# A new global order of steps in a GSA attention + MoE transformer kernel on 8 cores

### Which function is being tuned?

```python
# x: (32, 256, 128)
x = layernorm(x + gsa_attention(x))   # part A: gated slot attention, 8 heads, 64 slots, two scans over time
# part B and M, on each sequence of the batch:
nx  = layernorm(x, ln1)
x2  = x + causal_attention(nx)        # 16 heads of 8, Wqkv, softmax, Wo
nx2 = layernorm(x2, ln2)
gates = top-2 softmax of nx2 @ gate_W # 8 experts
moe = sum_e gates[e] * (gelu(nx2 @ fc1[e].T + b1[e]) @ fc2[e].T + b2[e])   # F = 512, all 8 experts computed
x   = layernorm(x + x2 + moe)
```

### What does the change do?

Only the string `SCHEDULE` changes. All steps of the parts A, B and M are there as before, in another global order; of the warm-up matmuls `W0.w` 20 are left of 48. Before `A0.proj` seven of them stand where twelve stood. `B0.pqk` is now followed by steps of A2 up to `A2.softmax0` before `B0.sc0`; `B1.pqk`, `B2.pqk` and `B3.pqk` have more steps of A3, M0, M1 and B2 behind them before the `sc0` of their batch. The order from the middle of M2 on, left out here, differs little.

```diff
 SCHEDULE = """
-W0.w0 W0.w1 W0.w2 W0.w3 W0.w4 W0.w5 W0.w6 W0.w7 W0.w8 W0.w9 W0.w10 W0.w11 A0.proj A1.proj A0.gf A0.kt A0.pt0 A1.gf
-A1.kt A1.pt0 A0.gp A1.gp A0.y0 A0.y1 A0.pt1 A1.y0 A1.y1 W0.w12 A0.dv A0.yt0 W0.w13 A0.yt1 A0.kty0 A0.kty1 A0.kty2
-A0.ht0 A0.ht1 A1.pt1 A0.ht2 A0.ok0 A0.ok1 A1.dv A1.yt0 A0.softmax0 A0.softmax1 A1.yt1 A1.kty0 W0.w14 A1.kty1 A1.kty2
-W0.w15 A1.ht0 A0.qet0 A0.qet1 A1.ht1 W0.w16 A1.ht2 A0.r0 A0.r1 A1.ok0 A1.ok1 A1.softmax0 A0.ov0 A0.ov1 W0.w17
-A1.softmax1 A0.og W0.w18 A1.qet0 A1.qet1 A1.r0 W0.w19 A1.r1 W0.w20 A1.ov0 A0.ot W0.w21 A0.pr A0.x1 A2.proj A1.ov1
-A1.og A2.gf A2.kt A2.pt0 A1.ot A2.gp A1.pr W0.w22 A2.y0 W0.w23 W0.w24 W0.w25 W0.w26 W0.w27 W0.w28 A1.x1 W0.w29 B0.x1c
-A2.y1 W0.w30 A2.pt1 W0.w31 W0.w32 W0.w33 W0.w34 W0.w35 W0.w36 W0.w37 B0.nht B0.pqk A2.dv W0.w38 W0.w39 A2.yt0 A2.yt1
-W0.w40 A2.kty0 A2.kty1 A2.kty2 W0.w41 A2.ht0 B0.sc0 B0.sc1 A2.ht1 A2.ht2 W0.w42 B0.sc2 W0.w43 B0.sc3 B0.sc4 A2.ok0
-A2.ok1 B0.sc5 B0.sc6 B0.sc7 W0.w44 W0.w45 B0.sc8 B0.sc9 A2.softmax0 A2.softmax1 B0.sc10 B0.sc11 A2.qet0 A2.qet1 W0.w46
-A2.r0 W0.w47 B0.mt A2.r1 A2.ov0 A2.ov1 B0.s0 B0.s1 A2.og B0.s2 B0.s3 B0.s4 B0.av0 B0.s5 B0.s6 A2.ot B0.s7 B0.s8 B0.av1
-A2.pr A2.x1 B0.s9 A3.proj B0.s10 B0.av2 B0.s11 B0.av3 B0.tr0 B0.tr1 B0.at B0.pr2 A3.gf A3.kt B0.nh2 A3.pt0 B0.lg A3.gp
-B0.gate B0.gt B1.x1c M0.up0 M0.up1 A3.y0 A3.y1 A3.pt1 B1.nht M0.up2 B1.pqk A3.dv M0.gelu0 A3.yt0 M0.up3 M0.up4 A3.yt1
-A3.kty0 A3.kty1 A3.kty2 A3.ht0 A3.ht1 A3.ht2 M0.gelu1 M0.up5 B1.sc0 A3.ok0 B1.sc1 B1.sc2 B1.sc3 A3.ok1 A3.softmax0
-B1.sc4 A3.softmax1 A3.qet0 M0.up6 B1.sc5 B1.sc6 A3.qet1 B1.sc7 A3.r0 A3.r1 B1.sc8 M0.up7 B1.sc9 B1.sc10 B1.sc11 A3.ov0
-M0.up8 M0.up9 A3.ov1 M0.gelu2 B1.mt M0.up10 M0.up11 M0.gelu3 M0.gelu4 M0.up12 M0.gelu5 B1.s0 M0.up13 B1.s1 M0.up14
-M0.up15 B1.s2 B1.s3 B1.s4 B1.av0 B1.s5 B1.s6 B1.s7 B1.s8 B1.av1 B1.s9 B1.s10 B1.av2 B1.s11 A3.og A3.ot B1.av3 M0.gelu6
-M0.b2 M0.down0 B1.tr0 M0.gelu7 M0.down1 B1.tr1 A3.pr M0.down2 B1.at B1.pr2 M0.down3 M0.down4 B1.nh2 M0.down5 B1.lg
-M0.down6 A3.x1 M0.down7 M0.down8 B1.gate M0.down9 M0.down10 B1.gt B2.x1c M0.down11 M0.down12 B2.nht M0.down13 B3.x1c
-B2.pqk M0.down14 M0.down15 B3.nht M0.end0 M1.up0 M1.up1 M1.up2 B2.sc0 M1.gelu0 M1.up3 B2.sc1 M1.up4 M1.gelu1 M0.end1
-M1.up5 B2.sc2 B2.sc3 M1.up6 B2.sc4 B2.sc5 M1.up7 M1.up8 M1.up9 M1.gelu2 M1.up10 M1.up11 M1.gelu3 M1.gelu4 M1.up12
-B2.sc6 B2.sc7 B2.sc8 B2.sc9 B2.sc10 B2.sc11 M1.gelu5 M1.up13 M1.up14 B2.mt M1.up15 B3.pqk M1.gelu6 B2.s0 B2.s1 M1.b2
-M1.down0 B2.s2 B2.s3 B2.s4 B2.av0 B2.s5 B3.sc0 M1.gelu7 B3.sc1 B3.sc2 B3.sc3 B2.s6 M1.down1 B3.sc4 B2.s7 M1.down2
-B2.s8 M1.down3 M1.down4 B3.sc5 M1.down5 B3.sc6 B3.sc7 B3.sc8 B2.av1 B3.sc9 B3.sc10 B2.s9 B2.s10 B2.av2 B2.s11 M1.down6
-B3.sc11 B2.av3 M1.down7 M1.down8 B2.tr0 B2.tr1 M1.down9 B3.mt M1.down10 M1.down11 M1.down12 B2.at B3.s0 B3.s1 B2.pr2
-B3.s2 B3.s3 M1.down13 M1.down14 B3.s4 B3.av0 B3.s5 B2.nh2 M1.down15 M1.end0 B3.s6 B2.lg B3.s7 M1.end1 M2.up0 M2.up1
-B3.s8 B3.av1 B3.s9 B3.s10 B3.av2 B3.s11 B2.gate M2.up2 M2.gelu0 M2.up3 B3.av3 M2.up4 M2.gelu1 M2.up5 M2.up6 M2.up7
-M2.up8 M2.up9 M2.gelu2 M2.up10 M2.up11 M2.gelu3 M2.gelu4 M2.up12 M2.gelu5 M2.up13 B2.gt M2.up14 M2.up15 M2.gelu6
...
+W0.w0 W0.w1 W0.w2 W0.w3 W0.w4 W0.w5 W0.w6 A0.proj A1.proj A0.gf A0.kt A0.pt0 A1.gf A0.gp A1.kt A1.pt0 A1.gp W0.w7
+W0.w8 A0.y0 A0.y1 A0.pt1 A0.dv A1.y0 A1.y1 A0.yt0 A0.yt1 A0.kty0 A0.kty1 A0.kty2 A0.ht0 W0.w9 W0.w10 A0.ht1 A1.pt1
+A0.ht2 A0.ok0 A0.ok1 A1.dv A1.yt0 A1.yt1 A1.kty0 A0.softmax0 W0.w11 A1.kty1 A1.kty2 A0.softmax1 A0.qet0 W0.w12 A0.qet1
+A1.ht0 A1.ht1 A1.ht2 A0.r0 A0.r1 A1.ok0 A1.ok1 A1.softmax0 A1.softmax1 A0.ov0 A0.ov1 A0.og A1.qet0 A1.qet1 W0.w13
+A1.r0 A0.ot W0.w14 A1.r1 A1.ov0 A0.pr A0.x1 A2.proj A1.ov1 A2.gf A1.og A2.kt A2.pt0 A1.ot A1.pr A2.gp A1.x1 B0.x1c
+B0.nht A2.y0 A2.y1 A2.pt1 B0.pqk W0.w15 W0.w16 A2.dv A2.yt0 A2.yt1 A2.kty0 A2.kty1 A2.kty2 A2.ht0 A2.ht1 A2.ht2 A2.ok0
+A2.ok1 A2.softmax0 B0.sc0 B0.sc1 B0.sc2 B0.sc3 B0.sc4 B0.sc5 B0.sc6 B0.sc7 B0.sc8 B0.sc9 B0.sc10 A2.softmax1 A2.qet0
+B0.sc11 W0.w17 A2.qet1 A2.r0 B0.mt A2.r1 W0.w18 A2.ov0 W0.w19 A2.ov1 B0.s0 B0.s1 B0.s2 B0.s3 A2.og B0.s4 B0.av0 B0.s5
+A2.ot B0.s6 B0.s7 A2.pr B0.s8 A2.x1 B0.av1 B0.s9 B0.s10 B0.av2 B0.s11 A3.proj B0.av3 B0.tr0 B0.tr1 B0.at A3.gf A3.kt
+B0.pr2 A3.pt0 B0.nh2 B0.lg A3.gp B0.gate B0.gt B1.x1c M0.up0 M0.up1 B1.nht A3.y0 A3.y1 A3.pt1 B1.pqk A3.dv A3.yt0
+M0.up2 A3.yt1 A3.kty0 A3.kty1 A3.kty2 A3.ht0 A3.ht1 M0.gelu0 M0.up3 M0.up4 M0.gelu1 A3.ht2 A3.ok0 M0.up5 A3.ok1 M0.up6
+M0.up7 A3.softmax0 A3.softmax1 A3.qet0 B1.sc0 A3.qet1 M0.up8 B1.sc1 B1.sc2 B1.sc3 B1.sc4 B1.sc5 B1.sc6 B1.sc7 M0.up9
+M0.gelu2 B1.sc8 B1.sc9 B1.sc10 B1.sc11 A3.r0 M0.up10 M0.up11 B1.mt A3.r1 M0.gelu3 M0.gelu4 A3.ov0 M0.up12 M0.gelu5
+M0.up13 B1.s0 B1.s1 M0.up14 M0.up15 B1.s2 B1.s3 A3.ov1 B1.s4 B1.av0 B1.s5 B1.s6 B1.s7 A3.og B1.s8 B1.av1 B1.s9 B1.s10
+B1.av2 B1.s11 A3.ot B1.av3 M0.gelu6 M0.b2 M0.down0 B1.tr0 B1.tr1 M0.gelu7 M0.down1 B1.at M0.down2 B1.pr2 M0.down3
+M0.down4 B1.nh2 M0.down5 B1.lg M0.down6 A3.pr M0.down7 M0.down8 B1.gate M0.down9 M0.down10 B1.gt B2.x1c M0.down11
+M0.down12 B2.nht A3.x1 B3.x1c M0.down13 B2.pqk M0.down14 M0.down15 B3.nht M1.up0 M0.end0 M1.up1 M1.up2 M1.gelu0 M1.up3
+M1.up4 M1.gelu1 M1.up5 M1.up6 M1.up7 M1.up8 M1.up9 B2.sc0 B2.sc1 B2.sc2 B2.sc3 B2.sc4 M1.gelu2 B2.sc5 B2.sc6 B2.sc7
+B2.sc8 B2.sc9 B2.sc10 B2.sc11 M1.up10 M1.up11 B2.mt B3.pqk M1.gelu3 M1.gelu4 M1.up12 M1.gelu5 B2.s0 B2.s1 M1.up13
+M1.up14 B2.s2 M1.up15 B2.s3 B2.s4 B2.av0 B2.s5 B2.s6 M0.end1 M1.gelu6 M1.b2 M1.down0 B2.s7 M1.gelu7 M1.down1 M1.down2
+M1.down3 M1.down4 M1.down5 B2.s8 B2.av1 B3.sc0 B3.sc1 B3.sc2 B2.s9 B3.sc3 B3.sc4 B2.s10 B2.av2 B3.sc5 B3.sc6 B3.sc7
+B2.s11 M1.down6 B3.sc8 B3.sc9 B3.sc10 M1.down7 B3.sc11 B2.av3 M1.down8 M1.down9 B2.tr0 B3.mt M1.down10 B2.tr1
+M1.down11 B2.at M1.down12 B2.pr2 B3.s0 M1.down13 B3.s1 B3.s2 M1.down14 B3.s3 B3.s4 B3.av0 B2.nh2 M1.down15 M1.end0
+B3.s5 B2.lg B3.s6 M2.up0 M2.up1 M1.end1 B3.s7 B3.s8 B2.gate M2.up2 M2.gelu0 M2.up3 B3.av1 B3.s9 B3.s10 M2.up4 M2.gelu1
+M2.up5 B3.av2 M2.up6 M2.up7 B3.s11 M2.up8 M2.up9 M2.gelu2 M2.up10 M2.up11 M2.gelu3 M2.gelu4 B3.av3 M2.up12 M2.gelu5
...
```

More of the change, by code:

```diff
@@ L91 @@
-B3.s8 B3.av1 B3.s9 B3.s10 B3.av2 B3.s11 B2.gate M2.up2 M2.gelu0 M2.up3 B3.av3 M2.up4 M2.gelu1 M2.up5 M2.up6 M2.up7
-M2.up8 M2.up9 M2.gelu2 M2.up10 M2.up11 M2.gelu3 M2.gelu4 M2.up12 M2.gelu5 M2.up13 B2.gt M2.up14 M2.up15 M2.gelu6
-B3.tr0 B3.tr1 M2.b2 M2.down0 B3.at M2.gelu7 M2.down1 M2.down2 M2.down3 M2.down4 M2.down5 M2.down6 B3.pr2 M2.down7
-M2.down8 B3.nh2 M2.down9 M2.down10 B3.lg M2.down11 M2.down12 M2.down13 B3.gate M2.down14 M2.down15 M2.end0 M3.up0
-M3.up1 M3.up2 M3.gelu0 M3.up3 M3.up4 M3.gelu1 M3.up5 M3.up6 M3.up7 M2.end1 M3.up8 M3.up9 M3.gelu2 B3.gt M3.up10
@@ L96 @@
-M3.up11 M3.gelu3 M3.gelu4 M3.up12 M3.gelu5 M3.up13 M3.up14 M3.up15 M3.gelu6 M3.b2 M3.down0 M3.gelu7 M3.down1 M3.down2
-M3.down3 M3.down4 M3.down5 M3.down6 M3.down7 M3.down8 M3.down9 M3.down10 M3.down11 M3.down12 M3.down13 M3.down14
-M3.down15 M3.end0 M3.end1
+W0.w0 W0.w1 W0.w2 W0.w3 W0.w4 W0.w5 W0.w6 A0.proj A1.proj A0.gf A0.kt A0.pt0 A1.gf A0.gp A1.kt A1.pt0 A1.gp W0.w7
+W0.w8 A0.y0 A0.y1 A0.pt1 A0.dv A1.y0 A1.y1 A0.yt0 A0.yt1 A0.kty0 A0.kty1 A0.kty2 A0.ht0 W0.w9 W0.w10 A0.ht1 A1.pt1
+A0.ht2 A0.ok0 A0.ok1 A1.dv A1.yt0 A1.yt1 A1.kty0 A0.softmax0 W0.w11 A1.kty1 A1.kty2 A0.softmax1 A0.qet0 W0.w12 A0.qet1
@@ new lines @@
+B3.s5 B2.lg B3.s6 M2.up0 M2.up1 M1.end1 B3.s7 B3.s8 B2.gate M2.up2 M2.gelu0 M2.up3 B3.av1 B3.s9 B3.s10 M2.up4 M2.gelu1
+M2.up5 B3.av2 M2.up6 M2.up7 B3.s11 M2.up8 M2.up9 M2.gelu2 M2.up10 M2.up11 M2.gelu3 M2.gelu4 B3.av3 M2.up12 M2.gelu5
+M2.up13 B2.gt M2.up14 M2.up15 B3.tr0 B3.tr1 M2.gelu6 M2.b2 M2.down0 M2.gelu7 M2.down1 M2.down2 B3.at M2.down3 M2.down4
+M2.down5 M2.down6 B3.pr2 M2.down7 M2.down8 B3.nh2 M2.down9 M2.down10 B3.lg M2.down11 M2.down12 M2.down13 B3.gate
+M2.down14 M2.down15 M2.end0 M3.up0 M3.up1 M3.up2 M3.gelu0 M3.up3 M3.up4 M3.gelu1 M3.up5 M2.end1 M3.up6 M3.up7 M3.up8
@@ L99 @@
+M3.up9 M3.gelu2 B3.gt M3.up10 M3.up11 M3.gelu3 M3.gelu4 M3.up12 M3.gelu5 M3.up13 M3.up14 M3.up15 M3.gelu6 M3.b2
+M3.down0 M3.gelu7 M3.down1 M3.down2 M3.down3 M3.down4 M3.down5 M3.down6 M3.down7 M3.down8 M3.down9 M3.down10 M3.down11
+M3.down12 M3.down13 M3.down14 M3.down15 M3.end0 M3.end1
 """
```

### What did one profiled run look like?

The page is one execution under the profiler, slowest core; times in us unless marked ns, Lnnn a source line. Parts: engine busy times, 40 slices in busy tenths (PEclk is TensorE's granted clock), DMA queues, the critical chain, the costliest instruction groups (busy, mean ns, idle before and its releaser), DMA issues.

```text
span 444.5 us, 7123 instructions; the slowest of 8 cores (434.3 to 444.5 us)
## 1 busy us (share of the span) xinstructions
PE 341.5 (77%) x2900; PEld 262.7 (59%) x2900; DVE 257.3 (58%) x693; ACT 144.6 (33%) x194; POOL 86.9 (20%) x127
## 2 busy tenths in 40 slices
PE   4849898788167996673889888478719999988995
PEld 4526676557145753362567677355518886787685
DVE  0443796545249334675596366849905657857843
ACT  1574211441002254423035730113341247322410
POOL 2655234732002123211110210800000010000000
PEclk9968999868658689687789989879967999999998
DMA  7000000009710000006000000420050000000000
GB/s 188 19 1 0 2 2 3 24 1 256 174 28 0 5 13 1 0 14 57 1 4 2 1 1 0 51 22 12 14 59 1 1 4 14 0 1 1 13 0 13
DMA packets 11101, 11.20 MB, mean 25 GB/s; under 512 B 892, under 2 KB 10300, under 8 KB 10812
## 3 DMA queue, kind: packets, MB, share of 16 engines
q1 hardware_dynamic: 11068, 10.74, 12.2%
HBM read 6.97 MB, written 0.52 MB: 17 GB/s over the span
## 4 chain that ended last, share of the span: by engine, by line
PE 48%; DVE 23%; DMA 8%; SPq 8%; ACT 5%; POOL 4%; issue 3%; POOLq 0%; DVEq 0%; ACTq 0%
PE ps L504 46%; DMA Qst_attn<-parts_attn 5%; DVE hx L1194 5%; SPq L474 4%; SPq L472 4%; DVE nmax_attn L1103 3%; DMA arena<-arena 2%; DMA k_proj<-in_k_proj 1%; ACT pT_attn L1320 1%; DVE arena L938 1%; DVE arena L982 1%; POOL arena L1446 1%; POOL fc2s L1446 1%; DVE arena L981 1%; DMA Qst_attn<-mT_attn 1%
## 5 line engine op out<-in xcount | busy, mean ns | idle before, releaser
L504 PE MATMUL ps<-arena 64*64 64x64 f32 (+11 forms) x890 | 57.0, 265 | 13.5 <-DMA arena<-arena 9.1
L1194 DVE TENSOR_SCALAR hx<-ps,fc1bs 128x256 f32<-128x256 f32 x128 | 55.1, 478 | 17.4 <-PE ps L504 17.2
L504 PE MATMUL ps<-fc2s,hx 128*128 128x128 f32 x512 | 64.2, 282 | 0.0
L504 PEld LDWEIGHTS ps<-fc2s,hx 128*128 128x128 f32 x512 | 61.9, 198 | 0.4 <-issue 0.2
L504 PEld LDWEIGHTS ps<-arena 64*64 64x64 f32 (+5 forms) x890 | 40.1, 149 | 26.5 <-issue 10.8
L504 PE MATMUL ps<-nx2T_attn,fc1s 128*128 128x256 f32 x192 | 52.8, 418 | 1.8 <-DVE hx L1194 1.2
L1353 ACT ACTIVATE hx<-hx 128x1024 f32<-128x1024 f32 x32 | 33.6, 1055 | 34.3 <-DVE hx L1194 34.2
L504 PEld LDWEIGHTS ps<-nx2T_attn,fc1s 128*128 128x128 f32 x192 | 37.2, 207 | 11.2 <-DVE hx L1194 5.5
L1206 DVE SCALAR_TENSOR_TENSOR acc<-ps,gatesm,acc 128x128 f32<-128x128 f32 x64 | 21.8, 348 | 31.4 <-PE ps L504 31.1
L1103 DVE TENSOR_REDUCE nmax_attn<-ps 128x2 f32<-128x512 f32 (+1 forms) x36 | 23.0, 681 | 22.6 <-PE ps L504 22.6
L504 PE MATMUL ps<-Kst_attn,Qst_attn 96*128 96x128 bf16 (+1 forms) x96 | 15.3, 274 | 26.3 <-DMA Qst_attn<-parts_attn 23.5
(11 more groups left out here) (312 smaller groups left out, 551.5 us busy)
## 6 DMA issues: line engine op xcount, KB each, us to landing
fc1s<-in_fc SPq DMA_DIRECT2D x1, 2048.0 KB, 9.8
fc2s<-in_fc SPq DMA_DIRECT2D x1, 2048.0 KB, 16.2
Qst_attn<-parts_attn SPq DMA_DIRECT2D x18, 64.0 KB
Kst_attn<-parts_attn SPq DMA_DIRECT2D x18, 64.0 KB
arena<-arena SPq DMA_DIRECT2D x12, 64.0 KB
k_gates<-in_k_gates SPq DMA_DIRECT2D x1, 517.0 KB, 6.3
out_dram<-xo SPq DMA_DIRECT2D x4, 128.0 KB, 1.8
arena<-in_x_T SPq DMA_DIRECT2D x3, 128.0 KB, 2.0
```

The lines of the kernel that those rows point to most:

```text
L504: return nc.tensor.matmul(o, l, r, start=start, stop=stop, skip_group_check=onto)
L1194: last = V.tensor_scalar(hx[:, e, f, :], bank[6 + (u + 1) % 2][:, k * N:(k + 1) * N], fc1bs[:, e * FC + f:e * FC + f + 1], None, ALU.add)
```

### How fast was the old version?

| | |
|---|---|
| time, median of 3 runs | 444.1 us (lowest 443.48) |
| the profiled execution, its own time | 446.26 us |
| its span on the slowest core (core 4) | 444.5 us |
| spans of the cores | 434.3 to 444.5 us |
| mean granted TensorE clock of core 4 | 0.878 |
| TensorE matmul busy | 341.5 us (77%) |
| VectorE busy | 257.3 us (58%) |
| ScalarE, GpSimd busy | 144.6 us (33%), 86.9 us (20%) |
| chain that ended last | PE 48%, DVE 23%, DMA 8%, SyncE queue 8%, ACT 5%, POOL 4% |

### Did it help?

Change in run time: -9.4%.

The new order takes 402.25 us (median of 4, 401.35 to 404.14) against 444.65 us for the kernel before beside it: ratio 0.906, 95% interval 0.900 to 0.912, so about 42 us less. The forecast was 421 us with a range of 407 to 436.

What follows compares the result with a forecast made beforehand. TensorE, in order, was taken to be held at four first-score stops, 35.1 us idle. 444.1 - 23 (stops filled) - 1 (warm-ups) + 1 (lower clock, as the reflection names it) = 421 us, range 407 to 436.

Steps and rivals of the forecast that it cites:

- TensorE's stops before the first scores bound the kernel there: At B0.sc0 to B3.sc0 in-order TensorE waits for copies of stacked queries and keys, idle 35.1 us together.
- Independent work exists for all four stops, and VectorE has room: Between each batch's projection and first scores: steps of A2, A3, experts, B2 fill in; VectorE busy 2.9 of 12 us.
- I take 6 us at B0, 4 at B1, 6 at B2 and 7 at B3, 23 in all: Recovered at the four first-score stops, from idle windows of 9.5, 8.0, 8.5 and 9.1 us.
- A lower granted clock after thinner stretches may eat about 1 us: Behind stretches thinned of work: 1 us lost; the forecast sum has + 1, which the prediction's text does not explain.
- The discounts for the moved work being a chain of two engines and for the expert weights in transfer: At the four stops: TensorE-VectorE chains and weights delaying B0 copies prevent full recovery; 23 of 35.1 us taken.
- The warm-ups taken out give about 1 us: 28 matmuls, 10.8 us of TensorE, mostly fill idle time; five at the start save 1.9 us, half given away.
- The way to the other side: Early attention's clock falls, batched scores wait for VectorE's maxima: gain lost, about 442 us; within 2% 0.13, slower 0.04.

### Why was the forecast right in direction and too small?

The main cause of the 42 us: in the old order TensorE, which takes its steps in the order of the list, stood before the first score matmul of each batch until the copies of its queries and keys had landed, 32.6 us in all, and ran at a granted clock of about 0.5 for some 5 us behind the three longer stops. The new order puts independent work there; the waits fell to 2.5 us. With only the four first-score steps moved back up in the new order, 28.4 us of waiting returned, and a core that ran at its usual clock took 430.3 us on average in place of 398.0; in the old order such a core takes 436.7.

Point by point:

- **TensorE's stops before the first scores bound the kernel there.** Right. One such stop of 6.6 us put back into the new order made it 10 to 11 us slower.
- **Independent work exists for all four stops, and VectorE has room.** Right. The copy waits fell by 30.1 us, and all of TensorE's idle time by 29.4, so the moved work brought almost no new waiting on balance. VectorE was busy 257 us in both kernels, and the part behind the last copies took 86.5 us before and 86.9 after.
- **"I take 6 us at B0, 4 at B1, 6 at B2 and 7 at B3, 23 in all" (the first scores of the four batches).** Mis-sized, for a measured 29.4 us of idle time. The stops were read from windows of idle time. In the one around B0 the stop goes on past its end: it was 14.1 us long and lost 11.5. In the one of B2, 266 to 288 us, 6.3 of the 8.5 idle us were a wait for VectorE's normalisation of the next sequence, of which the new order keeps 5.1; the stop at B2 itself was 2.6 us. B1 lost its 6.8 us and B3 its 8.9. By stretches TensorE's idle time fell by 9.1 us around B0 (6 forecast), 8.2 around B1 (4 forecast) and 12.2 around B2 and B3 together. There 13 were forecast, which came near by luck, one too high and one too low. The discounts for the moved work being a chain of two engines and for the expert weights in transfer were too large: TensorE's waits for VectorE did grow, from 43.2 to 50.8 us, but those for ScalarE shrank from 10.7 to 3.6.
- **"A lower granted clock after thinner stretches may eat about 1 us."** Wrong in sign, and the larger miss. The stops themselves had held the clock down: between the first unit of M0 and B2's projection the granted clock rose from 0.89 to 0.98 and the same steps needed 65.5 us of TensorE in place of 71.0. In the next stretch it rose from 0.85 to 0.97, and 58.1 us became 52.1. That the clock alone is worth time was shown by the old order with idle matmuls in its stops: 433.9 us, 10 us less (7.6 to 12.3), though every useful step waited as before. The Trainium skill, TensorE: Matmul & The Clock Gate, Part 1, says the default state is the throttled one and activity releases it. The traces agree: matmuls whose result nobody reads were enough to raise the granted clock behind the stops from 0.5 to 1.00.
- **The warm-ups taken out give about 1 us.** Near enough. Taken out alone, in the old order, they gave 2.7 us (0.5 to 4.9). Their share of busy time, 10.8 us, was a bad measure of their price: they mostly filled waits, and one takes 0.23 us at full clock.
- **The way to the other side: the clock falls for want of warm-ups, and the scores wait for VectorE's maxima.** Both are seen in little. Up to B0's projection the clock was 0.85 in place of 0.89, and that stretch still got 3.7 us shorter (1.7 of it because the first load landed at 4.1 in place of 5.8 us, which varied from 3.9 to 5.8 among the runs, whatever the order). Matmuls waited 1.3 us for the maxima, before 2.3, but weight loads 8.2 us, before 5.7, and the maxima's share of the chain that ended last rose from 3% to 5%. That is far from the 30 us of copy waits that went.

In the two traces the 44.9 us between the spans are 29.4 us of idle and 15.5 us of busy time of TensorE. Of the latter 3.8 us lie in the first stretch, where most warm-ups went, and 11.5 in the two stretches whose clock rose. Around B0 the clock gave nothing: TensorE was busy 55.6 and 55.1 us there, and 70 small matmuls put ahead of the first scores took 7.06 us at a granted clock of 0.55, against 4.24 us in the old order. Added up from the experiments the sum is 444.65 - 30.1 - 10 = 404.6 us, and the warm-ups' 2.7 make it 401.9, against 402.25 measured. Those terms come from different kernels and overlap somewhat (the 10 us include a gain at B0 that the new order does not have), so the closeness is not a proof. How the clock's share divides between the four stops was not tried.

### What carries over to other kernels?

Where an in-order engine waits for a transfer, first list the steps that do not need it and put them between the request and the first use. Here 30.1 of 32.6 us of such waits were gained, as the other engines had room there. Before you price a stop, find it in the engine's timeline and read what ended it: a window of idle time can hold another wait, as the one around B2 did. Price a stop of TensorE as its length plus what the half clock behind it costs (here a stop of 6.6 us cost 10), and look for that stretch by the duration of one repeated matmul shape. Where there was nothing useful to put in, idle matmuls into a bank about to be overwritten still bought back the second part here, once they reached to the end of the stop.

### What did the runs show of the hardware?

- Idle matmuls in the middle of a kernel paid: 135 of them in four stops, some 31 us of extra TensorE activity at 0.23 us each, made the kernel 10 us faster. Half as many made it only 3 us faster (0.7 to 5.1).
- The clock behind a stop came in two levels. The same four score matmuls took 0.40 us (full clock, 2.4 GHz) behind 0.6, 0.95, 2.6 and 3.9 us of idle time, and 0.61 us (half, 1.2 GHz) behind 4.75, 6.6, 6.8, 8.5, 8.9 and 14.1 us. The length of the stop does not decide alone: in the new order, behind 2.5 us at B0, the first four took 0.52 us and the next four 0.63, and behind the 2.6 us at B2 in the kernel before the next four, 1.8 us later, took 0.63 as well.
- With copies of 64 KB issued from one queue, the issues themselves took 0.61 to 0.66 us each, so from the first of a batch's 12 issues to the end of the last it was 7.9 us at B1 and B2 and 8.3 at B3. At B0, with the expert weights in transfer, it was 13.9 us.
